# Attention of a macaron block: the row maxima of all four head classes in one VectorE operation, ahead of both subtractions

## The chip, the cores and the metric

The kernel runs on one core of a Trainium2 chip. The core has TensorE (PE: matrix products and transposes into PSUM), VectorE (DVE), ScalarE (ACT), GpSimd (POOL) and SyncE (SP, which issues DMAs). Each engine works through its own queue in order, and the engines meet only at semaphores. The metric is the time of one execution on the device in microseconds (us). Lower is better.

## What is computed

The reference is a transformer block in macaron form over 8192 tokens of 128 channels, all in float32: half a feed-forward step, attention, half a feed-forward step.

```python
x = x + 0.5 * ffn(layernorm(x))      # top-1 of 8 experts per token, 128 -> 512 -> 128, relu
x = x + attention(layernorm(x))
x = x + 0.5 * ffn(layernorm(x))

def attention(X):                     # X: 32 sequences x 256 tokens x 128 channels
    H, R, D = 16, 4, 8                # heads, classes, channels of a head
    # head h uses only the tokens t with t % 4 == h % 4: 64 of the 256 of a sequence
    scores = einsum('bsqhd,bskhd->bshqk', sq, sk) / sqrt(D)   # 64 x 64 for each head
    probs = softmax(scores, axis=-1)
    ctx = einsum('bshqk,bskhd->bsqhd', probs, sv)             # back to the tokens it came from
```

A class is the set of the four heads that use the same quarter of the tokens.

## The kernel before

The kernel has three stages. In the first feed-forward stage and in the last, the tokens are sorted by expert into tiles of 128 rows, and TensorE multiplies each of the 71 tiles of a stage with the weights of its expert (lines 1212 and 1223). Between the two lies the attention, and the change is there.

The attention runs over 16 chunks of 512 tokens (two sequences each). It is written as a software pipeline: every engine has a function `attention_step(j)`, called for j from -3 to 17, and one call works on several chunks at different depths. In step j,

- TensorE multiplies normalised input of chunk j+2 with the weights (L1260), transposes the input of chunk j+3 (L1158), makes the routing logits of chunk j-2 (L1178), the scores of chunk j+1 (L1286), transposes the probabilities of chunk j (L1297) and the attended values of chunk j-1 (L1308), transposes q and k of chunk j+2 (L1319), and multiplies the probabilities of chunk j with its values (L1330);
- VectorE divides the attended values of chunk j-1 by the sums (L1007, L1009), takes moments of chunk j-2 (L731), takes the row maxima of the scores of chunk j+1 (L1032) and subtracts them (L1034), places the values of chunk j+2 (L1053) and copies a transpose (L1059);
- ScalarE takes the exponentials of chunk j+1 (L668), and copies q and k out of PSUM (L656, L658), the probabilities' transposes (L650) and the projections (L639, L642);
- GpSimd adds the attended values to the input (L480), and in between scatters rows to their experts (L557).

After every fourth chunk VectorE also routes a group of four chunks for the last stage, over three steps: `take_logits` (L778), then, after the scores of the next chunk, `pick` (L802 to L816), which TensorE waits for in `rank` (L1188), then `place_rows` (L828 to L838), whose result (L838) the scatters of GpSimd wait for.

The scores of a chunk lie in the PSUM tensor `classes`, one bank for each of the four classes, in columns 0 to 255. The upper half of the first of these banks, columns 256 to 511, is `qkT`, where L1319 puts the transposes of q and k. So TensorE may write `qkT` only when VectorE has read the first two classes for the last time:

```python
                    if j + 1 >= 0:
                        pe.wait_ge(shifted, 2 * (j + 1) + 1)
```

`shifted` is raised by each of the two subtractions of a chunk. The wait above is for the first of the two, the one over classes 0 and 1. The scores of the following chunk, and the routing logits, wait for both. In `shift(s)`, `own()` is a wait of VectorE for its own earlier results.

The order on every engine is the order in which the program is written.

Of the kernel before, what the change touches and what calls it, by code (L numbers as in the profile page):

```python
# [7 lines left out]
ALU = mybir.AluOpType  # L8
ACT = mybir.ActivationFunctionType
AX = mybir.AxisListType  # L10
# [9 lines left out]
HEADS, HEAD_DIM, R = 16, 8, 4  # L20
CLASS_HEADS = HEADS // R
# [31 lines left out]
def macaron_kernel(nc, x, w_qkv, b_qkv, gate_w, gate_b, w1, b1, w2, b2, consts, out):  # L53
# [4 lines left out]
    CHUNKS = TOKENS // (P * R)  # L58
# [45 lines left out]
    SEQ = P // 2  # L104
# [90 lines left out]
    with ExitStack() as ctx:  # L195
        def sb(name, shape, dt=F32):
            return ctx.enter_context(nc.sbuf_tensor(name, shape, dt))
# [6 lines left out]
        classes = ctx.enter_context(nc.psum_tensor("classes", [P, R, 512], F32))  # L204
# [100 lines left out]
        row_max = sb("row_max", [P, R * CLASS_HEADS])  # L305
# [379 lines left out]
        def _(dve):  # L685
            count = [0]

            def done(ins):

                count[0] += 1  # L690
                return ins.then_inc(v_done, 1)

            def own():

                dve.wait_ge(v_done, count[0])
# [32 lines left out]
            def moments(use, c):  # L728

                for i in range(c * R, (c + 1) * R):  # L730
                    done(nc.vector.bn_stats(stats[use][:, i, :], x_sb[:, i, 0:D]))  # L731
# [40 lines left out]
            def take_logits(k):  # L772
                at, n = groups[k][0] * R, groups[k][1] * R
                dve.wait_ge(logits_done, sum(groups[k]) + k[0] * CHUNKS)
                if k[1]:
                    dve.wait_ge(logits_ready, k[1])
                own()
                done(nc.vector.tensor_tensor(raw[:, 0:n], logits_of(k), raw_x1[:, at:at + n, :], ALU.add))  # L778
                own()
                dve.sem_inc(logits_taken, 1)  # L780
# [39 lines left out]
            def place_rows(k):  # L820

                n = groups[k][1] * R
                t = slice(0, n)
                base = region_row if k[1] == 0 else next_row[phases[phase_no[k] - 1]][:]
                dve.wait_ge(ranks_done, phase_no[k] + 1)
                ranks = ranks_of(k).rearrange("p (t e) -> p t e", e=E)
                own()
                done(nc.vector.tensor_tensor(place[:, t], ranks[:, 0:n, :], per_expert(base, n), ALU.add))  # L828
                done(nc.vector.tensor_tensor(next_row[k][:], ranks[:, n, :], base, ALU.add))
                yield  # L830
                own()
                done(nc.vector.tensor_tensor(place[:, t], place[:, t], onehot[:, t], ALU.mult))
                yield
                own()
                done(nc.vector.tensor_reduce(rows_f[:, t], place[:, t], AX.X, ALU.add))
                yield
                own()
                nc.vector.tensor_copy(rows[k][:], rows_f[:, t]).then_inc(routed, 1)  # L838
                yield
# [84 lines left out]
            def whole(steps):  # L924
                for _ in steps:
                    pass
# [70 lines left out]
            def attention_step(j):  # L997

                if 0 <= j - 1 < CHUNKS:
                    n = j - 1  # L1000
                    dve.wait_ge(ctx_done, n + 1)
                    if n >= 2:
                        dve.wait_ge(att_T_done, n - 1)
                        dve.wait_ge(x2_ready, n - 1)
                    mine = attended[:, n % 2]
                    got = bank[6][:, 0:R * ROWS * PAIR].rearrange("p (w d) -> p w d", d=HEAD_DIM + 1)
                    done(nc.vector.reciprocal(inv_sum[:], got[:, :, HEAD_DIM]))  # L1007
                    own()
                    nc.vector.tensor_tensor(mine, got[:, :, 0:HEAD_DIM],  # L1009
                                            inv_sum[:].unsqueeze(2).to_broadcast([P, R * CLASS_HEADS, HEAD_DIM]),  # L1010
                                            ALU.mult).then_inc(ctx_used, 1)
                if 0 <= j - 2 < CHUNKS:
                    dve.wait_ge(x2_ready, j - 1)
                    moments("ffn1", j - 2)

                if 0 <= j + 1 < CHUNKS:
                    dve.wait_ge(scores_done, j + 2)

                placing = None
                for g in range(LAST[1]):  # L1020
                    seen = sum(groups[1, g])
                    if j == seen + 1:
                        take_logits((1, g))
                    if j == seen + 3:
                        placing = place_rows((1, g))
                        next(placing)

                def shift(s):
                    n = j + 1
                    sc = classes[:, 2 * s:2 * s + 2, 0:CLASS_HEADS * SEQ].rearrange("p r (h q) -> p r h q", q=SEQ)  # L1030
                    m = row_max[:, 8 * s:8 * s + 8].rearrange("p (r h) -> p r h", r=2)
                    done(nc.vector.tensor_reduce(m, sc, AX.X, ALU.max))  # L1032
                    own()
                    nc.vector.tensor_tensor(  # L1034
                        probs[:, n % 2, 2 * s:2 * s + 2, :].rearrange("p r (h q) -> p r h q", q=SEQ), sc,
                        m.unsqueeze(3).to_broadcast([P, 2, CLASS_HEADS, SEQ]), ALU.subtract).then_inc(shifted, 1)

                if 0 <= j + 1 < CHUNKS:
                    shift(0)
                if 0 <= j + 1 < CHUNKS:  # L1040
                    shift(1)
                if 0 <= j + 2 < CHUNKS:
                    n = j + 2
                    dve.wait_ge(qkv_scaled, n + 1)
                    for b in range(2):
                        s = slice(b * SEQ, (b + 1) * SEQ)
                        for h in range(2):
                            col = h * (HEAD_DIM + 1)

                            def pair(v):  # L1050
                                return v[s].rearrange("p r (w h d) -> p r w h d", h=2, d=HEAD_DIM)[:, :, :, h, :]

                            last = nc.vector.tensor_tensor(  # L1053
                                v_pairs[h * SEQ:(h + 1) * SEQ, n % V_SLOTS, :, :, b, col:col + HEAD_DIM],
                                pair(qkv[:, 2, :, :]), pair(bqkv_sb[:, :, 2 * CLASS_CH:]), ALU.add)
                    last.then_inc(v_ready, 1)
                if 0 <= j - 1 < CHUNKS:
                    dve.wait_ge(att_T_done, j)
                    nc.vector.tensor_copy(att_T[:], bank[0][:, 0:P]).then_inc(att_T_copied, 1)  # L1059
                if placing:  # L1060
                    whole(placing)
# [69 lines left out]
            for j in STEPS:  # L1131
                attention_step(j)
                for g in range(LAST[1]):
                    seen = sum(groups[1, g])
                    if j == seen + 2:
                        whole(pick((1, g)))
                if j == LIST_TURN:
                    whole(list_tiles((1, 0)))
# [269 lines left out]
```

## Time and profile before

| | us |
|---|---|
| median of 3 runs | 457.48 (457.43 to 460.05) |
| the profiled execution, its own time | 456.25 |
| its span, from the first to the last instruction | 454.4 |
| its attention stage, about | 193 to 302 |

The page of the profile gives for each engine the share of the span in which it was busy: TensorE 90%, ScalarE 74%, VectorE 70%, GpSimd 68%. These are means over stages with different limits; what an edit in the attention is worth is to be read from the attention's own rows. The granted clock of TensorE was 0.969 of full speed on average over the run.

### The profile page before, as it was taken

The page shows a single profiled execution, that of the slowest core. Times are in us where ns is not written, and L with a number is a line of the kernel's source. Part 1 is how long each engine was busy: PE and PEld are TensorE (multiplying, and loading weights), DVE is VectorE, ACT ScalarE, POOL GpSimd, SP SyncE. Part 2 cuts the span into 40 slices and gives each one's busy share as a digit, 9 for nine tenths or more (in the row PEclk, how much of TensorE's full clock was granted, in tenths as well). Part 3 has the DMA queues.
Part 4 walks back from the last instruction along what each step waited for, and adds up shares of the span by engine and source line. Part 5 has one row for each costly group of instructions (what it writes and reads, how often), then busy time and mean ns, then how long its engine had stood idle before and what let it go on. Part 6 is the DMA issues. An engine that isn't in the chain of part 4 may idle for free.

```text
span 454.4 us, 13379 instructions
## 1 busy us (share of the span) xinstructions
PE 410.3 (90%) x3915; PEld 389.4 (86%) x3915; DVE 315.9 (70%) x1234; ACT 335.1 (74%) x976; POOL 309.0 (68%) x359
## 2 busy tenths in 40 slices
PE   4999799999999999969988888839799999999993
PEld 4999699999999999957776666729799999999993
DVE  3679588986666666547989999876678655555551
ACT  2222298878888888689998878427688888888871
POOL 2357777777777777684040788878777776777764
PEclk9999999999999999989999999568999999999998
DMA  8991414442344215830000101021533315421110
GB/s 223 339 345 59 127 56 131 118 144 80 98 107 113 69 50 137 235 99 1 2 2 3 44 27 51 26 86 40 155 93 110 105 57 148 127 73 45 36 45 12
DMA packets 54245, 43.39 MB, mean 95 GB/s; under 512 B 9853, under 2 KB 48002, under 8 KB 54176
## 3 DMA queue, kind: packets, MB, share of 16 engines
q1 hardware_dynamic: 44816, 24.41, 20.5%
q0 software_dynamic: 8640, 17.52, 11.3%
q8 instruction: 35, 0.57, 0.5%
q10 hardware_dynamic: 720, 0.61, 0.5%
q14 instruction: 34, 0.28, 0.2%
HBM read 23.82 MB, written 19.62 MB: 96 GB/s over the span
## 4 chain that ended last, share of the span: by engine, by line
PE 75%; DVE 8%; POOL 7%; issue 3%; DMA 2%; ACT 2%; SPq 1%; POOLq 0%; DVEq 0%; ACTq 0%
PE classes L1223 27%; PE bank L1212 18%; PE classes L1212 9%; PE classes L1168 5%; PE bank L1158 4%; POOL sorted_rows L557 3%; PE bank L1202 3%; PE bank L1260 2%; DVE probs L1034 1%; PE bank L1330 1%; DMA x_sb<-in_x 1%; DVE row_max L1032 1%; POOL x_sb L513 1%; PE classes L1286 1%; DMA tile_rows<-sorted_rows 1%
## 5 line engine op out<-in xcount | busy, mean ns | idle before, releaser
L557 POOL DMA_INDIRECT sorted_rows<-x_sb,rows x128 | 124.9, 975 | 60.1 <-issue 23.2
L1223 PE MATMUL classes<-w_sb,hT 128*128 x1136 | 149.5, 275 | 0.4 <-DVE y_rows L965 0.4
L1223 PEld LDWEIGHTS classes<-w_sb,hT 128*128 128x128 f32 x1136 | 137.7, 192 | 0.6 <-issue 0.6
L596 ACT ACTIVATE hT<-bank,stage_w 128x128 f32<-128x128 f32 x380 | 108.9, 371 | 32.5 <-PE bank L1212 32.0
L1212 PE MATMUL bank<-xT,stage_w 128*128 128x128 f32 x760 | 102.1, 278 | 0.5 <-DVE xT L951 0.3
L614 ACT ACTIVATE stage_w<-w_pack 128x516 f32 x142 | 91.6, 649 | 5.5 <-DVEq L917 5.1
L1212 PEld LDWEIGHTS bank<-xT,stage_w 128*128 128x128 f32 x760 | 94.1, 195 | 0.9 <-issue 0.9
L565 POOL DMA_INDIRECT out_x<-y_rows,tile_rows x71 | 70.7, 996 | 25.9 <-issue 12.3
L565 POOL DMA_INDIRECT x<-y_rows,tile_rows x71 | 70.6, 994 | 24.4 <-issue 9.8
L951 DVE COPY xT<-bank 128x128 f32<-128x128 f32 x142 | 41.1, 290 | 65.7 <-PE bank L1202 64.8
L596 ACT ACTIVATE hT<-classes,stage_w 128x128 f32<-128x128 f32 x188 | 53.8, 371 | 17.1 <-PE classes L1212 17.1
L935 DVE TENSOR_SCALAR x_stage<-tile_rows 128x128 f32<-128x128 f32 x142 | 50.9, 363 | 4.6 <-DMA tile_rows<-sorted_rows 4.4
L965 DVE SCALAR_TENSOR_TENSOR y_rows<-classes,residual 128x128 f32<-128x128 f32 x142 | 41.3, 291 | 17.9 <-PE classes L1223 5.8
L1212 PE MATMUL classes<-xT,stage_w 128*128 128x128 f32 x376 | 50.8, 279 | 0.8 <-issue 0.8
L1212 PEld LDWEIGHTS classes<-xT,stage_w 128*128 128x128 f32 x376 | 46.6, 195 | 1.3 <-issue 1.3
L1202 PE MATMUL bank<-cst,x_stage 128*128 128x128 f32 x142 | 39.3, 280 | 7.6 <-DVE x_stage L935 7.6
L588 ACT ACTIVATE xc_T<-bank 128x512 f32<-128x512 f32 x32 | 19.9, 623 | 35.4 <-PE bank L1158 35.4
L957 DVE SCALAR_TENSOR_TENSOR residual<-w_pack,tile_rows 128x128 f32<-128x128 f32 x142 | 40.8, 288 | 4.3 <-issue 2.3
L1158 PE MATMUL bank<-cst,x_sb 128*128 128x128 f32 x128 | 27.9, 358 | 6.6 <-DMA x_sb<-in_x 6.4
L731 DVE BATCH_NORM_STATS2 stats_sb<-x_sb 128x6 f32<-128x128 f32 x128 | 27.2, 278 | 3.1 <-DMA x_sb<-in_x 2.5
L1168 PEld LDWEIGHTS classes<-gate_c,xc_T 128*128 128x128 f32 x128 | 29.2, 333 | 0.0
L1158 PEld LDWEIGHTS bank<-cst,x_sb 128*128 128x128 f32 x128 | 20.7, 196 | 8.9 <-issue 5.5
(132 smaller groups left out, 520.0 us busy)
## 6 DMA issues: line engine op xcount, KB each, us to landing
tile_rows<-sorted_rows SPq DMA_DIRECT2D x142, 68.0 KB
x_sb<-x SPq DMA_DIRECT2D x16, 268.0 KB, 5.7
x_sb<-in_x SPq DMA_DIRECT2D x16, 256.0 KB, 6.0
w_pack<-in_w SPq DMA_DIRECT2D x8, 256.0 KB, 5.8
sorted_rows<-x_sb,rows POOLq DMA_INDIRECT x128
w_sb<-in_w SPq DMA_DIRECT2D x8, 256.0 KB, 6.8
sorted_rows<-filler SPq DMA_DIRECT2D x17, 68.0 KB, 5.7
x<-y_rows,tile_rows POOLq DMA_INDIRECT x71
```

Source lines behind the costliest of these rows:

```text
L557: pool.indirect_dma_start(out=sorted_rows, out_offset=bass.IndirectOffsetOnAxis(ap=rows[k][:, t:t + 1], axis=0), in_=x_sb[:, groups[k][0] ...
L565: pool.indirect_dma_start(out=(x1, out)[f], out_offset=bass.IndirectOffsetOnAxis(ap=tile_no[:, s, :], axis=0), in_=y_rows[:, s, 0:(OUT_W, ...
L596: last = nc.scalar.activation(hT[:, n % HIDDEN, c, :], bank[n % HIDDEN][:, c * P:(c + 1) * P], ACT.Relu, bias=stage_w[:, n % WEIGHT_SLOTS, ...
L614: nc.scalar.activation(stage_w[:, n % WEIGHT_SLOTS, :], w_pack[:, bass.ds(expert[i], 1), 0:STAGED], ACT.Copy).then_inc(w_staged, 1)
L935: nc.vector.tensor_scalar(x_stage[:, n % DEEP, :], tile_rows[:, s, 0:D], tile_rows[:, s, C_MEAN:C_MEAN + 1], tile_rows[:, s, C_RSTD:C_RSTD ...
L951: nc.vector.tensor_copy(xT[:, n % DEEP, :], bank[6 + n % 2][:, 0:P]).then_inc(xT_copied, 1)
L965: nc.vector.scalar_tensor_tensor(out=y_rows[:, s, 0:D], in0=bank[4 + n % 2][:, 0:D], scalar=0.5, in1=residual[:, n % 3, :], op0=ALU.mult, ...
L1158: last = nc.tensor.transpose(bank[stream_bank(n)][:, r * P:(r + 1) * P], x_sb[:, c * R + r, 0:D], ident)
L1168: last = nc.tensor.matmul(logits_bank(k)[:, t * E:(t + 1) * E], xc_T[:, n % 2, r, :], gate_c[:], start=True, stop=True)
L1202: nc.tensor.transpose(bank[6 + n % 2][:, 0:P], x_stage[:, n % DEEP, :], ident).then_inc(xT_done, 1)
L1212: last = nc.tensor.matmul(bank[n % HIDDEN][:, c * P:(c + 1) * P], stage_w[:, w, c * P:(c + 1) * P], xT[:, n % DEEP, :], start=True, stop=True)
L1223: last = nc.tensor.matmul(bank[4 + n % 2][:, 0:D], hT[:, n % HIDDEN, c, :], w2_sb[:, bass.ds(expert[i], 1), c, :], start=(c == 0), stop=(c ...
```

## The change

The maxima of all four classes are taken by one operation with 1024 input columns and 16 results for each partition, ahead of both subtractions. The two subtractions stay as they are, one after the other.

```diff
+                def maxima():
+                    done(nc.vector.tensor_reduce(
+                        row_max[:].rearrange("p (r h) -> p r h", r=R),
+                        classes[:, :, 0:CLASS_HEADS * SEQ].rearrange("p r (h q) -> p r h q", q=SEQ), AX.X, ALU.max))
+                    own()
+
                 def shift(s):
                     n = j + 1
                     sc = classes[:, 2 * s:2 * s + 2, 0:CLASS_HEADS * SEQ].rearrange("p r (h q) -> p r h q", q=SEQ)
                     m = row_max[:, 8 * s:8 * s + 8].rearrange("p (r h) -> p r h", r=2)
-                    done(nc.vector.tensor_reduce(m, sc, AX.X, ALU.max))
-                    own()
                     nc.vector.tensor_tensor(
                         probs[:, n % 2, 2 * s:2 * s + 2, :].rearrange("p r (h q) -> p r h q", q=SEQ), sc,
                         m.unsqueeze(3).to_broadcast([P, 2, CLASS_HEADS, SEQ]), ALU.subtract).then_inc(shifted, 1)
 
                 if 0 <= j + 1 < CHUNKS:
+                    maxima()
                     shift(0)
-                if 0 <= j + 1 < CHUNKS:
                     shift(1)
```

The place on VectorE, chunk 7 (the step in which the first group is picked), before:

```order
721 L1032 TENSOR_REDUCE row_max<-classes 128x8 [waits scores_done]
722 L1034 TENSOR_TENSOR probs<-classes,row_max 128x512 [waits v_done]
723 L1032 TENSOR_REDUCE row_max<-classes 128x8
724 L1034 TENSOR_TENSOR probs<-classes,row_max 128x512 [waits v_done]
725 L1053 TENSOR_TENSOR v_pairs<-qkv,bqkv_sb 64x8x8 [waits qkv_scaled]
726 L1053 TENSOR_TENSOR v_pairs<-qkv,bqkv_sb 64x8x8 x3
727 L1059 COPY att_T<-bank 128x128 [waits att_T_done]
728 L802 TENSOR_REDUCE top<-logits 128x16 [waits logits_ready]
```

and with the change (`row_max` holds the maxima, `probs` the shifted scores, `v_done` is VectorE's wait for itself):

```order
714 L1029 TENSOR_REDUCE row_max<-classes 128x16 [waits scores_done]
715 L1038 TENSOR_TENSOR probs<-classes,row_max 128x512 [waits v_done]
716 L1038 TENSOR_TENSOR probs<-classes,row_max 128x512
717 L1057 TENSOR_TENSOR v_pairs<-qkv,bqkv_sb 64x8x8 [waits qkv_scaled]
718 L1057 TENSOR_TENSOR v_pairs<-qkv,bqkv_sb 64x8x8 x3
719 L1063 COPY att_T<-bank 128x128 [waits att_T_done]
720 L802 TENSOR_REDUCE top<-logits 128x16 [waits logits_ready]
```

One maximum and one wait for VectorE's own result are gone; the first subtraction now stands behind a maximum of twice the size, the second directly behind the first. All 16 chunks have this pattern.

On TensorE no instruction moves. Here stands what its queue holds around the wait on `shifted`, from the scores of chunk 3 (`classes<-k_by_head,q_T`) to those of chunk 4, before; with the change only the line numbers differ:

```order
989 L1286 MATMUL classes<-k_by_head,q_T 64x256 [waits shifted,k_ready,q_ready]
990 L1286 MATMUL classes<-k_by_head,q_T 64x256 x7
991 L1297 MATMUL bank<-cst,probs 128x128 [waits exp_done,ctx_used]
...
995 L1308 MATMUL bank<-cst,attended 128x128 [waits att_T_copied,xc_copied,ctx_used]
996 L1319 MATMUL classes<-cst,qkv 128x128 [waits q_ready,k_ready,shifted,qkv_scaled]
997 L1319 MATMUL classes<-cst,qkv 128x128
998 L1330 MATMUL bank<-v_pairs,probsT 64x18 [waits probsT_copied,v_ready]
...
1002 L1260 MATMUL bank<-wqkv_c,xc_T 128x104 [waits qkv_scaled,xc_copied]
1003 L1260 MATMUL bank<-wqkv_c,xc_T 128x104 x3
1004 L1158 MATMUL bank<-cst,x_sb 128x128 [waits att_T_copied,xc_copied,x_loaded6]
1005 L1158 MATMUL bank<-cst,x_sb 128x128 x3
1006 L1178 MATMUL classes<-gate_by_class,att_T 128x32 [waits att_T_copied,shifted]
1007 L1286 MATMUL classes<-k_by_head,q_T 64x256 [waits shifted,k_ready,q_ready]
```

The wait of row 996 is for the first subtraction, and rows 998 to 1007 are queued behind it.

## Rows read from the trace of the kernel before

**Rows 1.** The page: the chain that ended last, its shares by engine.

```profile
PE 75%; DVE 8%; POOL 7%; issue 3%; DMA 2%; ACT 2%; SPq 1%; POOLq 0%; DVEq 0%; ACTq 0%
```

**Rows 2.** The chain in order of time, one step: start, length, what.

```profile
226.18 0.70 PE classes L1286 x16
...
226.90 0.70 DVE row_max L1032
...
227.63 0.70 DVE probs L1034
...
228.42 0.41 PE classes L1319 x2
228.84 1.04 PE bank L1330 x32
229.88 1.07 PE bank L1260 x8
...
231.71 0.70 PE classes L1286 x16
```

**Rows 3.** Timeline of that step: start, length, engine, line; in brackets idle before.

```profile
228.24 0.68 DVE L1032 TENSOR_REDUCE row_max<-classes 128x8 f32<-128x512 f32 x1
228.42 0.41 PE L1319 MATMUL classes<-cst,qkv 128*128 128x128 f32 x2 [0.38 <-DVE probs L1034]
228.95 0.69 DVE L1034 TENSOR_TENSOR probs<-classes,row_max 128x512 f32<-128x512 f32 x1
229.56 0.91 DVE L1053 TENSOR_TENSOR v_pairs<-qkv,bqkv_sb 64x64 f32<-64x64 f32 x4
230.99 0.29 DVE L1009 TENSOR_TENSOR attended<-bank,inv_sum 128x128 f32<-128x128 f32 x1
```

**Rows 4.** Line 1034's own view, all chunks: who waited for it (us, times).

```profile
  PE classes L1319: 5.1, 9
```

**Rows 5.** Timeline, first subtraction and L1319 of chunks 0, 1 and 2.

```profile
200.03 0.69 DVE L1034 TENSOR_TENSOR probs<-classes,row_max 128x512 f32<-128x512 f32 x1
201.00 0.69 PE L1319 MATMUL classes<-cst,qkv 128*128 128x128 f32 x2 [1.79 <-ACT raw_x L642]
206.62 0.41 PE L1319 MATMUL classes<-cst,qkv 128*128 128x128 f32 x2 [0.60 <-issue]
211.03 0.69 DVE L1034 TENSOR_TENSOR probs<-classes,row_max 128x512 f32<-128x512 f32 x1
211.89 0.41 PE L1319 MATMUL classes<-cst,qkv 128*128 128x128 f32 x2
```

**Rows 6.** Timeline, chunks 7 to 9 and 14: VectorE, TensorE and GpSimd.

```profile
242.32 0.29 DVE L802 TENSOR_REDUCE top<-logits 128x16 f32<-128x128 f32 x1
250.47 0.69 PE L1286 MATMUL classes<-k_by_head,q_T 32*64 32x256 f32 x16
250.77 1.09 POOL L557 DMA_INDIRECT sorted_rows<-x_sb,rows  x1 [5.83 <-DVE rows L838]
251.69 0.67 DVE L1032 TENSOR_REDUCE row_max<-classes 128x8 f32<-128x512 f32 x1
281.03 0.69 PE L1286 MATMUL classes<-k_by_head,q_T 32*64 32x256 f32 x16
281.98 0.29 DVE L778 TENSOR_TENSOR raw<-classes,raw_x 128x128 f32<-128x128 f32 x1
```

**Rows 7.** Timeline, the end of the attention: GpSimd and VectorE meet.

```profile
290.90 0.46 POOL L536 TENSOR_TENSOR logits<-logits,gate_b_sb 128x128 f32<-128x128 f32 x1
290.94 0.28 DVE L1059 COPY att_T<-bank 128x128 f32<-128x128 f32 x1
291.39 0.29 DVE L802 TENSOR_REDUCE top<-logits 128x16 f32<-128x128 f32 x1 [0.17 <-POOL logits L536]
```

**Rows 8.** Windows: length, busy time of PE, PEld, DVE, ACT, POOL; then TensorE's granted clock.

```profile
243.00:244.00 1.00, 0.24 (x4) 0.13 (x3) 0.93 (x4) 1.00 (x6) 0.00 (x0) 1.00 0.00 0
286.00:287.00 1.00, 0.52 (x2) 0.50 (x2) 0.94 (x6) 1.00 (x3) 0.83 (x4) 0.63 0.18 61
```

## The prediction

> **What bounds the kernel now.** I read the page's chain first. It gives TensorE 75% of the span and VectorE 8% [rows 1], so VectorE decides in some places only, and the next question is whether the maxima and subtractions are among them. The chain in order of time answers that for a step of the attention [rows 2]: scores of chunk 5 at 226.18, the first maximum at 226.90, the first subtraction at 227.63, the transposes of q and k (L1319) at 228.42, then TensorE's own queue up to the scores of chunk 6 at 231.71. The loop takes 5.53 us, and only the first maximum and the first subtraction of VectorE stand in it; the second pair does not. The timeline shows the same from TensorE's side: L1319 starts after 0.38 us of idle time that the subtraction ended [rows 3]. Over all chunks that is so 9 times, 5.1 us together [rows 4]. L1319 starts 0.79 us after its subtraction did (227.63 to 228.42 [rows 2]); by that measure it waits for it in 4 more places, one of them the L1319 at 206.62 whose idle 0.60 us is booked as issue [rows 5]. So of the 15 chunks behind whose scores an L1319 comes, 13 have the first subtraction as the last release.
>
> Elsewhere in the attention VectorE's own queue is the chain: where it picks a group (after the subtractions of chunk 7 it starts that at 242.32 [rows 6]) and where it places rows. There the end of the second subtraction counts, not of the first.
>
> **What the change does to one chunk.** Before, from the start of the first maximum: first subtraction at 0.73 (226.90 to 227.63 [rows 2]), second maximum at 1.34, second subtraction at 2.05, next operation at 2.66 (229.56 - 226.90 [rows 3]). Three numbers come out of that: an operation over 512 columns whose follower waits for its result takes the queue for 0.72 or so, one whose follower does not wait 0.61, and its own length is 0.69.
>
> The new maximum has 512 columns more. The trace has no VectorE operation of 1024 columns here, so I bound the price. From a 128-column operation (0.29, the last of [rows 3]) to a 512-column one (0.69) it is 0.40 us for 384 columns, 0.53 for 512. The upper end is a whole second operation, 0.69. A lower end below zero is excluded, because the operation reads all the columns of the old one and as many again; nothing here shows a faster rate. I take 0.53, since two sizes of the same engine give it.
>
> - First subtraction: 0.73 + 0.53 = 1.26 instead of 0.73, so **0.53 later**.
> - Second subtraction: 1.26 + 0.61 = 1.87 instead of 2.05, and the queue is free at 2.48 instead of 2.66, so **0.18 earlier**. That is what one operation less is worth.
>
> Nothing is added on other engines. L1319 carries its delay to everything queued behind it on TensorE (L1330, L1260, L1158, L1178, the next scores) and to ScalarE, whose q and k copies wait for it.
>
> **The sum, chunk by chunk.**
>
> - Chunks 1, 3, 4, 5, 6, 9, 10: L1319 waits for the first subtraction, and the next chunk starts from TensorE. 7 x 0.53 = +3.73.
> - Chunk 0: the subtraction starts at 200.03, and L1319 could start at 200.82; it waits for ScalarE until 201.00 [rows 5]. Now 201.35: +0.35.
> - Chunk 2: 211.03 + 0.79 = 211.82 against 211.89 [rows 5]. Of 0.53, 0.07 is hidden: +0.46.
> - Chunk 7, where the pick follows on VectorE (242.32 [rows 6]): the path runs through the second subtraction, the pick and the rank. -0.18. TensorE reaches the rank 0.53 later, at about its old idle time's end: in the window 243 to 244 it was busy 0.24 of 1.00 us [rows 8], which covers 0.53. Chunk 11 is the same: -0.18.
> - Chunk 8: the scores of chunk 9 end at 250.47 + 0.69 = 251.16, and VectorE could take them at 251.26; it comes at 251.69 from its own queue [rows 6]. Now TensorE's end is 251.79 and VectorE's 251.51: the chain changes to TensorE, +0.10. Chunk 12 is built alike: +0.10.
> - Chunk 13: scores of chunk 14 start at 281.03, and VectorE could take its next operation at 281.82, does so at 281.98 [rows 6]: 0.53 less 0.16, +0.37.
> - Chunks 14 and 15: no projection is left for TensorE to do, and VectorE's queue leads to the next pick at 291.39: 2 x -0.18 = -0.36.
> - At that pick two paths meet. GpSimd, which scatters rows without a pause worth the name from 250.77 on [rows 6], delivers its logits at 290.90 + 0.46 = 291.36, and VectorE is through with its copy at 290.94 + 0.28 = 291.22, ready at about 291.25 [rows 7]. So 0.14 of VectorE's delay is hidden: -0.14. GpSimd's own start moves with VectorE's path up to chunk 8, and from there VectorE falls behind it.
>
> Sum: 3.73 + 0.35 + 0.46 - 0.36 + 0.20 + 0.37 - 0.36 - 0.14 = **+4.25 us**. Behind the pick everything hangs on it (rank, placing, the list of tiles, the loads of the last stage), so this goes to the end of the run in full. The span of 454.4 becomes 458.7, the profiled execution's own 456.25 becomes 460.5; the median shown is 1.23 above the profiled one, so the forecast is 457.48 + 4.25 = **461.7 us**.
>
> With 0.69 in place of 0.53 the ten places at which the first subtraction counts in full or in part pay 0.16 each more, the two switching ones (chunks 8 and 12) as well, 1.9 us, and the four gains of 0.18 shrink to 0.02, another 0.6: 464.3.
>
> **Rivals.**
>
> *The clock.* TensorE will wait some 0.91 us ahead of L1319 where it waited 0.38. Its granted clock falls from 2.4 to 1.2 GHz at about 286.3 (0.63 on average in the window from 286), with TensorE busy for 0.52 us of that window; yet it is full in the window from 243, with TensorE busy for 0.24 us [rows 8]. If it fell once more, TensorE's work from L1319 to the next scores, 3.29 us [rows 2], would go at about 1.7 times the length (L1319 took 0.69 at 201.00, and 0.41 at 206.62 [rows 5]), 2.3 us more: 464.0. Against it: per loop TensorE still has its 5.15 us of work (5.53 less 0.38) in 6.06. The same mechanism can work the other way by a microsecond, if the fall at 286.3 comes later against the work.
> The Trainium skill, TensorE: Matmul & The Clock Gate, Part 1: The HAM clock gate, says that the throttled state is the default and that activity releases it. By that rule a sparser attention risks the fall, as this rival has it; the window at 243 shows that such a gap alone did not bring one.
>
> *Part of the delay is hidden.* If the path through chunks 9 to 15 had slack against GpSimd's that the trace hides, or ScalarE ended some of the waits, only chunks 0 to 7 would count: 0.35 + 0.53 + 0.46 + 4 x 0.53 - 0.18 = +3.3, 460.8, and half of that if more steps are bound by other engines, 459.1. Against it: 0.14 us is all the slack at the meeting point.
>
> *The other side: faster.* The queue of VectorE is what counts in every step, and one operation less is worth 0.18 each: 16 x -0.18 = -2.9, 454.6. Its place is the second subtraction of every chunk, for which the next chunk's scores wait too; its point is where the ten delays of chunks 0 to 6, 9, 10 and 13 no longer outweigh the gains of the other six: with d for the delay of the first subtraction, 10 d - 0.41 (what the old waits of chunks 0, 2 and 13 hide) - 6 x 0.18 - 0.14 = 0, so d = 0.16, a maximum of 1024 columns in 0.85 us. For it: VectorE is busy for most of each step. Against it: 13 of 15 waits of L1319 end with the first subtraction.
> The Trainium skill, VectorE: DVE Perf Modes, Rules for kernel authors, says to minimise the number of operations, not of semaphores. By that rule this edit is a gain, and this rival's 454.6 is its time; the trace agrees only in that the queue is free 0.18 sooner.
>
> *It doesn't do what it says.* If the single maximum cost no more than the half one, the first subtraction would stand still and the second come 0.71 earlier (0.18 + 0.53), in the six chunks (7, 8, 11, 12, 14, 15) where VectorE's queue is the chain: -4.3, 453.2. The step from 128 to 512 columns speaks against it, and no row for it.
>
> **How the numbers follow.** The forecast's mechanism at about its size has 0.62, a fall of the clock or the dearer maximum 0.18, partly hidden 0.13, faster or no effect 0.07. About 1% (4.6 us, so above 462.05 or below 452.9) is what a measurement of this kernel can tell from no change; the forecast lies just inside it. Clock phase and rounding spread it by about 1 us either way, so of its 0.62 I put 0.24 above the line; with the 0.18 that makes 0.42 for slower. Faster by over 1% needs more than the full gain of the third rival: 0.03. The rest is 0.55. The range has to take in 459.1 and 464.3, with a little room for the clock's phase at the top: 458.2 to 465.0; below it lies what is left of the rivals on the other side.
>
> **What the profile will show.** The maximum of 1024 columns at 1.21 to 1.24 us, 16 of them. L1319's idle time (now four lines further down) of about 0.9 us in chunks 3, 4, 5 and 7, released by the subtraction. The loop of chunks 3 to 6 at 6.06 us instead of 5.53. The scores of chunk 9 about 3.8 us later than 250.47 (3.3 from chunks 0 to 7 and 0.5 from chunk 8), and GpSimd no longer the releaser of the last pick in the attention, VectorE being late by about 1 us. L1319 at 0.41 us up to chunk 14, as a sign of the full clock. The prediction is wrong if the loop stays at 5.53 (then L1319 did not wait for this), if the clock falls in between, or if the last stage, which starts later, makes up for it.

## The result, and the profile after

The changed kernel takes 464.28 us in the median of 4 runs (463.33 to 464.68) against 457.86 for the kernel before (4 runs, 457.43 to 460.05). The ratio is 1.0134, 95% interval 1.0109 to 1.0159. It is slower by 6.4 us. The forecast was 461.7, a loss of 4.25. The profiled execution has a span of 462.9 us against 454.4.

The forecast of VectorE's own queue came true. First the wide maximum's own view (the line is now 1029), then the timeline of chunk 4, in the columns of [rows 3].

```profile
L1029 DVE TENSOR_REDUCE row_max<-classes x16: 1212/1224/1226, 200.3 to 297.7; 128x16 f32<-128x1024 f32 x16
```

```profile
223.06 0.69 PE L1290 MATMUL classes<-k_by_head,q_T 32*64 32x256 f32 x16
...
223.85 1.22 DVE L1029 TENSOR_REDUCE row_max<-classes 128x16 f32<-128x1024 f32 x1 [0.91 <-PE classes L1290]
...
225.11 1.29 DVE L1038 TENSOR_TENSOR probs<-classes,row_max 128x512 f32<-128x512 f32 x2
...
225.91 0.41 PE L1323 MATMUL classes<-cst,qkv 128*128 128x128 f32 x2 [0.73 <-DVE probs L1038]
...
226.32 0.91 DVE L1057 TENSOR_TENSOR v_pairs<-qkv,bqkv_sb 64x64 f32<-64x64 f32 x4
...
228.94 0.69 PE L1290 MATMUL classes<-k_by_head,q_T 32*64 32x256 f32 x16
```

The maximum takes 1.22 us. The first subtraction starts 1.26 us behind its start, as forecast, and the values' placing 2.47 (2.66 before [rows 2, 3]). L1323, the old L1319, starts 2.06 us behind it, where it was 1.52.

Three things are not as forecast. TensorE idles 0.73 us ahead of L1323, not about 0.9. The loop of these chunks is 5.88 us (223.06 to 228.94), not 6.06. And the granted clock does not stay full. The same four windows of both traces, columns as in [rows 8] (the clock is the first of the last three numbers); first the kernel before, then the changed one:

```profile
208.00:228.00 20.00, 18.93 (x260) 14.87 (x256) 17.21 (x52) 19.56 (x58) 3.48 (x5) 1.00 0.01 2
228.00:248.00 20.00, 16.90 (x253) 13.57 (x253) 18.11 (x56) 16.87 (x49) 6.65 (x13) 1.00 0.01 2
248.00:268.00 20.00, 17.71 (x258) 14.45 (x255) 18.32 (x58) 18.32 (x53) 14.58 (x21) 1.00 0.08 26
268.00:286.00 18.00, 13.99 (x221) 10.98 (x219) 16.78 (x53) 14.30 (x43) 14.69 (x20) 1.00 0.16 54
```

```profile
208.00:228.00 20.00, 17.09 (x257) 13.82 (x258) 15.91 (x47) 17.55 (x52) 4.29 (x4) 1.00 0.01 2
228.00:248.00 20.00, 17.02 (x224) 13.81 (x224) 15.22 (x45) 16.46 (x48) 6.65 (x13) 0.90 0.01 2
248.00:268.00 20.00, 16.54 (x235) 13.61 (x235) 16.84 (x53) 15.40 (x46) 9.99 (x18) 0.93 0.08 26
268.00:286.00 18.00, 15.31 (x189) 12.76 (x188) 13.09 (x43) 13.48 (x39) 14.99 (x17) 0.78 0.11 37
```

Between 208 and 286 us TensorE's clock is full throughout in the kernel before. In the changed one it falls to 1.2 GHz four times: by windows of one microsecond, within those that begin at 233, 247, 267 and 281 (there until 288). The timeline shows a fall from the work's side, at chunk 6:

```profile
233.17 1.52 PE L1264 MATMUL bank<-wqkv_c,xc_T 128*128 128x104 f32 x8
...
234.48 1.06 PE L1162 MATMUL bank<-cst,x_sb 128*128 128x128 f32 x4
...
235.74 1.16 PE L1290 MATMUL classes<-k_by_head,q_T 32*64 32x256 f32 x16
```

One step earlier the same three took 1.14, 0.60 and 0.69 us. From chunk 5's scores to chunk 6's it is 6.80 us and not 5.88.

Where the time went, by the starts of the scores in the timeline, each counted from chunk 0's scores in its own trace (198.51 and 199.55):

| | before | changed | difference |
|---|---|---|---|
| scores of chunk 5 | 27.60 | 29.39 | +1.8 |
| scores of chunk 9 | 51.96 | 57.13 | +5.2 |
| scores of chunk 15 | 88.51 | 97.34 | +8.8 |
| the attention's last pick | 92.88 | 100.78 | +7.9 |
| the end of the span | 255.89 | 263.35 | +7.5 |

Chunk 0's scores themselves came 1.04 us later in the changed kernel's profiled execution; the edit does not touch what lies ahead of them, so that part of the difference between the spans is not counted as its work. The loss stands in the attention, and most of it in chunks 5 to 15, where the falls are.

### The profile page after: what moved, and what is told of

It is laid out like the page before. It is cut to its first block, busy times and chain, and to the rows that moved or that the text cites. A ratio compares the mean times of both kernels' runs of the same rounds, so it can differ in the third digit from the quotient of the medians.

```text
span 462.9 us, 13363 instructions
## 1 busy us (share of the span) xinstructions
PE 414.8 (90%) x3915; PEld 394.0 (85%) x3915; DVE 312.7 (68%) x1218; ACT 335.5 (72%) x976; POOL 308.5 (67%) x359
## 4 chain that ended last, share of the span: by engine, by line
PE 81%; DVE 9%; issue 3%; DMA 2%; ACT 1%; SPq 1%; POOLq 0%; POOL 0%; DVEq 0%; ACTq 0%
PE classes L1227 27%; PE bank L1216 18%; PE classes L1216 9%; PE bank L1162 5%; PE classes L1172 4%; PE bank L1264 4%; PE bank L1206 3%; PE bank L1334 3%; DVE row_max L1029 3%; PE classes L1290 3%; DVE probs L1038 2%; PE bank L1301 2%; DMA x_sb<-in_x 1%; PE classes L1323 1%; DMA tile_rows<-sorted_rows 1%
## 5 line engine op out<-in xcount | busy, mean ns | idle before, releaser
L1162 PE MATMUL bank<-cst,x_sb 128*128 128x128 f32 x128 | 29.4, 374 | 6.4 <-DMA x_sb<-in_x 6.4
L1029 DVE TENSOR_REDUCE row_max<-classes 128x16 f32<-128x1024 f32 x16 | 19.6, 1223 | 15.2 <-PE classes L1290 14.7
L1162 PEld LDWEIGHTS bank<-cst,x_sb 128*128 128x128 f32 x128 | 22.8, 210 | 7.2 <-issue 5.0
```

The lines of the kernel that those rows point to most:

```text
L1162: last = nc.tensor.transpose(bank[stream_bank(n)][:, r * P:(r + 1) * P], x_sb[:, c * R + r, 0:D], ident)
```

## Experiments

Eleven more runs were made, in three groups: ten edited kernels, and the changed kernel once more. Each is compared with runs of the kernel before on the same chip; the ratio to those is given with its 95% interval. The theories named in the expectations: A is that the longer idle time of TensorE brings its clock down, B that the later release alone makes the loss, C that the kernel before had a hidden wait that the change took away.

### The changed kernel, TensorE's idle time filled

```diff
                     pe.wait_ge(qkv_scaled, j + 3)
+                    if j + 1 >= 3:
+                        for _ in range(6):
+                            nc.tensor.transpose(bank[1][:, 0:P], w_pack[:, 0, 0:P], ident)
                     if j + 1 >= 0:
                         pe.wait_ge(shifted, 2 * (j + 1) + 1)
```

> The changed kernel, with six more transposes of TensorE ahead of L1319's wait for the first subtraction, from chunk 3 on. They write a PSUM bank that nobody reads at that time, so they change no result; they only fill about 0.67 of the 0.73 us in which TensorE idles there. Theory A (the clock): in the changed kernel's trace the granted clock fell to 1.2 GHz around 234, 248, 268 and 282 to 288, and each fall stretched TensorE's work by 1 to 2 us; the cause is the longer idle time. Filled, the falls between 206 and 286 should be gone and the time drop by 3 to 5 us, to 459.5 to 461.5, though no wait gets shorter. Theory B (the delay of the release alone makes the loss, the falls come by chance of the moment or from elsewhere): falls remain, 463.5 to 465.

Measured: 460.68 us (9 runs), ratio 1.0073 (1.0055 to 1.0091), where the changed kernel had 1.0134 (1.0109 to 1.0159). There are more instructions on the engine that carries the chain, and the time is 3.6 us less than 464.28. The windows of this kernel:

```profile
208.00:228.00 20.00, 18.81 (x272) 15.39 (x273) 15.92 (x47) 17.86 (x51) 4.75 (x6) 1.00 0.01 2
228.00:248.00 20.00, 18.92 (x277) 15.41 (x275) 16.59 (x51) 17.82 (x53) 6.90 (x14) 1.00 0.01 2
248.00:268.00 20.00, 18.52 (x263) 15.10 (x248) 17.16 (x50) 16.58 (x48) 12.39 (x18) 1.00 0.08 27
268.00:286.00 18.00, 16.87 (x250) 13.99 (x249) 16.46 (x53) 14.96 (x44) 14.46 (x18) 1.00 0.14 48
```

All falls in that stretch are gone and the loss is about halved, as theory A had it. The loop is 5.86 us (222.70 to 228.56), so the filling took away none of the 0.33 that the release costs. Its last pick again starts late for GpSimd's sake:

```profile
293.70 0.46 POOL L536 TENSOR_TENSOR logits<-logits,gate_b_sb 128x128 f32<-128x128 f32 x1
294.19 0.29 DVE L802 TENSOR_REDUCE top<-logits 128x16 f32<-128x128 f32 x1 [0.56 <-POOL logits L536]
```

Counted from chunk 0's scores (199.25) that pick starts at 94.94, 2.1 us behind the kernel before and 5.8 ahead of the changed one. At the end of the span (459.5) only 3.1 of those 5.8 us are left, 260.25 against 263.35. By windows of one microsecond the clock of the filled kernel stays at 1.2 GHz from 294 to 316 without a break; in the changed one it is there from 281 to 289, 302 to 306 and 308 to 320. No run settles whether that is what takes 2.7 us back.

### Control: the same filling in the kernel before

Three transposes in place of six, in the kernel before.

> Control: the kernel before with three such transposes in the same place (0.33 us of 0.38 us idle). Theory A: its clock was full there already, so nothing to win, within 0.5 us of before; a gain of 1 us at most from the stretch after 286, where the clock does fall. Theory B: the same, or a loss of up to 1 us if the transposes get in the way. If filling helped both kernels by the same amount, the clock would not explain the difference between them.

Measured: 456.79 us (11 runs), ratio 0.9997 (0.9981 to 1.0013). Filling is no gain of its own: it helps the kernel whose clock was falling, and not the one whose clock was full. What it gives the changed kernel is the price of the falls.

### Both half maxima first

```diff
                 def maxima():
-                    done(nc.vector.tensor_reduce(
-                        row_max[:].rearrange("p (r h) -> p r h", r=R),
-                        classes[:, :, 0:CLASS_HEADS * SEQ].rearrange("p r (h q) -> p r h q", q=SEQ), AX.X, ALU.max))
+                    for s in range(2):
+                        done(nc.vector.tensor_reduce(
+                            row_max[:, 8 * s:8 * s + 8].rearrange("p (r h) -> p r h", r=2),
+                            classes[:, 2 * s:2 * s + 2, 0:CLASS_HEADS * SEQ].rearrange("p r (h q) -> p r h q", q=SEQ),
+                            AX.X, ALU.max))
                     own()
```

> The order of the change without its merging: both half-size maxima first, then both subtractions. By the rows of before the first subtraction starts at 1.34 us (0.73 before, 1.26 in the changed kernel), the second at 1.95 (2.05, 1.87), and the queue is free at 2.56 (2.66, 2.48). Theory A and the sum of the prediction: the order is the loss, the merging a small gain, so this one is the slowest of the three, 464.5 to 466.5. Rival (something in the one wide maximum over four banks costs): as fast as before or near it, 458 to 461.

Measured: 464.84 us (4 runs), ratio 1.0194 (1.0130 to 1.0258). The order alone, with no wide operation in it, brings the whole loss; the interval doesn't tell it from the changed kernel. Its loop is 5.94 us (223.37 to 229.31), 0.06 longer than with the wide operation. Its clock fell as in the changed kernel too (mean 0.960 in the profiled run).

### The kernel before, with one copy moved into VectorE's own wait

```diff
                     done(nc.vector.tensor_reduce(m, sc, AX.X, ALU.max))
+                    if s == 1:
+                        copy_attended()
                     own()
```

`copy_attended` holds the wait for `att_T_done` and the copy of L1059, which no longer stands behind the values' placing.

> The kernel before with one move: the copy of the attended values' transpose (L1059) stands between the second maximum and the second subtraction, where VectorE waits for its own result, and no longer behind the values' placing. Theory C: in the kernel before, L1158 waited for that copy, unseen because the idle time is short, so that TensorE's path from L1319 to the next scores took 3.22 us where it takes 3.03 in the changed kernel. With the copy early that wait is gone and VectorE's queue is 0.11 us shorter a chunk: the loop goes from 5.53 to 5.34, and the time by 1.5 to 2.5 us, to about 456. Rival (the 0.19 us come from something else, as from ScalarE's copies being ready earlier): loop 5.53 as before, at most 0.7 us gained in the steps where VectorE's queue is the chain.

Measured: 455.87 us (10 runs), ratio 0.9977 (0.9956 to 0.9999), 1.2 us less than before where 1.5 to 2.5 were expected. The loop is 5.34 us, as theory C had it. Three chains in order of time show the hidden wait: the kernel before, the changed one, and this one, each with TensorE's last pieces ahead of the scores.

```profile
229.88 1.07 PE bank L1260 x8
230.95 0.62 PE bank L1158 x4
231.57 0.14 PE classes L1178 x2
```

```profile
227.36 1.07 PE bank L1264 x8
228.43 0.44 PE bank L1162 x4
228.87 0.14 PE classes L1182 x2
```

```profile
223.83 1.07 PE bank L1266 x8
224.90 0.44 PE bank L1164 x4
225.33 0.14 PE classes L1184 x2
```

The four transposes of the next input took 0.62 us of the chain before and 0.44 in the other two. Their row in the order of TensorE's queue lists `att_T_copied` among its waits. Before, the copy stood at the end of VectorE's chunk, and TensorE came for it just then. The timeline before:

```profile
222.89 0.41 PE L1319 MATMUL classes<-cst,qkv 128*128 128x128 f32 x2 [0.38 <-DVE probs L1034]
224.97 0.29 DVE L1059 COPY att_T<-bank 128x128 f32<-128x128 f32 x1
...
230.50 0.29 DVE L1059 COPY att_T<-bank 128x128 f32<-128x128 f32 x1
230.94 0.63 PE L1158 MATMUL bank<-cst,x_sb 128*128 128x128 f32 x4
...
267.45 0.63 PE L1158 MATMUL bank<-cst,x_sb 128*128 128x128 f32 x4 [0.16 <-DVE att_T L1059]
```

and the same copy in the changed kernel, with the L1323 ahead of it:

```profile
225.91 0.41 PE L1323 MATMUL classes<-cst,qkv 128*128 128x128 f32 x2 [0.73 <-DVE probs L1038]
227.26 0.29 DVE L1063 COPY att_T<-bank 128x128 f32<-128x128 f32 x1
```

Only at 267.45 does the profile show idle time for this wait; elsewhere the time of the matmuls before it reaches up to it. In the changed kernel the wait is gone, for two reasons that add up: VectorE's queue brings the copy 0.18 us sooner behind the maximum's start, and TensorE, released later, comes for it 0.53 later. Counted from the start of L1319 or L1323, the copy starts at 2.08 before and at 1.35 changed. So TensorE gets the whole hidden wait back, 0.18 to 0.19 us a chunk; that this is also the size of VectorE's gain is chance.

In this run the clock fell at 272, where it is full before, and what chunks 9 to 15 gained did not come out: VectorE stands 0.85 us at the last pick until GpSimd has delivered its logits. The fall is worth noting for theory A. This kernel idles less ahead of the wait than the kernel before, 0.20 us in the loop, but the last such gap before the fall is a long one, with a pick in that step:

```profile
262.73 0.41 PE L1325 MATMUL classes<-cst,qkv 128*128 128x128 f32 x2 [0.20 <-DVE probs L1041]
...
270.47 0.41 PE L1325 MATMUL classes<-cst,qkv 128*128 128x128 f32 x2 [1.11 <-issue]
```

### The moved copy, with filling

The last kernel with three filling transposes a chunk.

> The kernel before with the copy of the attended values' transpose between the second maximum and the second subtraction, and with three transposes of TensorE ahead of L1319's wait. Theory A and C together: in the run with the copy alone the loop was 5.34 us, but the clock fell once more, around 272; with the filling it should not, so the 1.2 us gained there become 2 to 3: 454 to 455.5. Rival (the fall at 272 cost nothing, since VectorE's queue was the chain there): as with the copy alone, ratio 0.997 to before.

Measured: 456.59 us (12 runs), ratio 1.0005 (0.9977 to 1.0034). The expectation of 454 to 455.5 missed. The fall at 272 is gone and the clock is full from 205 until 289, the loop is 5.33, and the scores of chunk 15 start at 284.14 where it was 287.02 before, but the last pick waits for GpSimd:

```profile
289.44 0.45 POOL L536 TENSOR_TENSOR logits<-logits,gate_b_sb 128x128 f32<-128x128 f32 x1
289.93 0.29 DVE L802 TENSOR_REDUCE top<-logits 128x16 f32<-128x128 f32 x1 [1.73 <-POOL logits L536]
```

Of 2.9 us gained up to chunk 15, 1.46 are left at the pick (289.93 against 291.39 [rows 7]); and by the end the span is 454.4, the same as before. What takes the rest behind the pick was not looked for.

### L1319 waiting for the second subtraction, before and changed

```diff
-        qkT = bank[2][:, 256:256 + 2 * P]
+        qkT = bank[5][:, 256:256 + 2 * P]
...
+                    if j + 1 < 0:
+                        pe.wait_ge(y_summed, WORK)
                     if j + 1 >= 0:
-                        pe.wait_ge(shifted, 2 * (j + 1) + 1)
+                        pe.wait_ge(shifted, 2 * (j + 1) + 2)
```

`qkT` now lies in the bank of the last class. The part left out adds ten filling transposes ahead of the wait from chunk 3 on, and the wait for `y_summed` makes the steps ahead of the first scores wait for the first feed-forward stage.

> The kernel before with the transposes of q and k put into the bank of the last class, so that L1319 waits for the second subtraction of a chunk instead of the first; ten filling transposes ahead of the wait keep TensorE busy. By the rows of before L1319 goes from 1.52 to 2.84 us behind the first maximum's start, so the loop from 5.53 to about 6.66 (L1158's wait falls away), and the time by 10 to 15 us, to 467 to 472. It is the base for the next kernel.

> The same move in the changed kernel: L1319 waits for the second subtraction. Theory (what the change costs is the later first subtraction, and only because L1319 waits for it): here the release comes 0.18 us earlier than in its base, so the very same edit is a gain, 0.15 to 0.2 in each of 15 chunks, 2 to 3 us less than the base. Rival (the wide maximum itself, or its span over four banks, slows something): equal to the base or slower.

Measured: 473.48 us for the base (4 runs, ratio 1.0367, 1.0332 to 1.0401), above the 467 to 472 expected, and 468.88 with the change (4 runs, ratio 1.0244, 1.0214 to 1.0273), a larger gain than the 2 to 3 expected. Base, then changed, the scores of two chunks in the full clock:

```profile
235.63 0.69 PE L1286 MATMUL classes<-k_by_head,q_T 32*64 32x256 f32 x16
...
242.27 0.69 PE L1286 MATMUL classes<-k_by_head,q_T 32*64 32x256 f32 x16
```

```profile
233.57 0.69 PE L1290 MATMUL classes<-k_by_head,q_T 32*64 32x256 f32 x16
...
240.03 0.69 PE L1290 MATMUL classes<-k_by_head,q_T 32*64 32x256 f32 x16
```

The loops are 6.64 and 6.46. The same edit that loses 6.4 us in the kernel as it is wins 4.6 where the second subtraction is the release. In the two traces it is 2.85 us at the last pick of the attention, counted from chunk 0's scores (108.55 and 105.70), and 0.18 in 15 chunks is 2.7. The rest was not followed up; in both traces the clock fell twice or more between 200 and 224, at different places. So it is neither the wide operation nor its four banks that cost something, but which of its results TensorE waits for.

### The changed kernel again

> The changed kernel once more, on the chip of these runs, to show that the falls of the clock come back. Theory A: ratio to before 1.011 to 1.016, and two to four falls between 206 and 295 us, though perhaps at other places. Rival (the four falls were of one execution): ratio 1.007 or less, no fall in between.

Measured: 465.32 us (4 runs), ratio 1.0169 (1.0141 to 1.0197). The falls are back, within the windows that begin at 228, 241, 262, 269 and 286; that is one more than the two to four expected, and the ratio lies just above the 1.011 to 1.016 expected. Over its four runs the mean granted clock was 0.945 to 0.955; over 17 runs of the kernel before beside it, 0.966 to 0.973 in all but one (0.958).

### Filling at the end of the attention too

In all three: 36 transposes in the step behind the last probabilities, and 20 behind the attention.

```diff
+                if j == CHUNKS:
+                    pe.wait_ge(qkv_scaled, CHUNKS)
+                    for _ in range(36):
+                        nc.tensor.transpose(bank[1][:, 0:P], w_pack[:, 0, 0:P], ident)
```

> The kernel with the copy between the second maximum and the second subtraction and three filling transposes a chunk, and now also 36 and 20 such transposes at the attention's end, where TensorE idles for about 4 and 2 us ahead of the last stage and then starts that stage at 1.2 GHz (its first tile takes 2.04 us where a later one takes 1.06). Theory A: the last stage starts at the full clock, its first four tiles end 1.5 to 3 us sooner, 453 to 455, faster than the kernel before by 0.4 to 1%. Rival (the first tiles are bound by the loads and VectorE, or the transposes come too late or too early to matter): as without them, 456 to 457.

> The kernel before with the three transposes a chunk and the same filling at the end: no change of VectorE's order. Theory A: 1 to 2.5 us less than before, 454.5 to 456. It is also the base for the next kernel.

> The changed kernel with six transposes a chunk and the same filling at the end. Here the clock is held up in both, so its distance to its base is what the order of VectorE's operations costs by itself. By the traces (loop 5.86 against 5.53, and the last pick bound by GpSimd) that is 2 to 2.5 us, 457 to 458.5. The prediction's sum without the clock was 4.25, 459 to 460.

| kernel | median of 12 runs | ratio to before |
|---|---|---|
| before, filled (base) | 457.38 | 0.9985 (0.9960 to 1.0010) |
| before, copy moved, filled | 456.64 | 0.9976 (0.9955 to 0.9997) |
| changed, filled | 460.36 | 1.0057 (1.0035 to 1.0079) |

All three expectations missed: 453 to 455 for the moved copy (its rival's 456 to 457 came true), 454.5 to 456 for the base, 457 to 458.5 for the changed kernel. The filling did what it should to the clock: the last stage's first tile takes 1.13 us on TensorE and not 2.04.

```profile
307.52 2.04 PE L1212 MATMUL classes<-xT,stage_w 128*128 128x128 f32 x8 [0.22 <-issue]
```

```profile
307.44 1.13 PE L1218 MATMUL classes<-xT,stage_w 128*128 128x128 f32 x8 [0.32 <-issue]
```

The first line is of the kernel before, the second of the one with the moved copy. It hardly moved the time. With the moved copy TensorE then stands nearly still around 318 to 320, until the rows of a tile have come by DMA, and the clock falls there:

```profile
318.00:320.00 2.00, 0.16 (x2) 0.00 (x0) 0.00 (x0) 1.91 (x6) 1.39 (x3) 1.00 0.55 142
320.00:322.00 2.00, 1.16 (x6) 0.98 (x7) 1.77 (x8) 0.00 (x0) 1.63 (x2) 0.90 0.67 188
322.00:324.00 2.00, 2.00 (x12) 2.00 (x11) 1.97 (x11) 0.00 (x0) 1.45 (x2) 0.50 0.61 148
```

The changed kernel with its clock held up is 3.0 us behind its base (460.36 - 457.38), 0.7%; in the first group it was 3.9 (460.68 - 456.79). The profiled run of this changed kernel has one fall inside the loop, around 215 to 219. That fall began ahead of the first filling, which stands in chunk 3's step:

```profile
217.66 1.15 PE L1290 MATMUL classes<-k_by_head,q_T 32*64 32x256 f32 x16
...
219.78 0.82 PE L1323 MATMUL bank<-cst,w_pack 128*128 128x128 f32 x6
```

So it does not show that the filling failed. The expectation for this kernel was too low by 2: its base came out 1.4 above the upper end of what was expected of it, and the distance between the two was 3.0 and not 2 to 2.5. The moved copy came out faster than both kernels by 0.2%, with an interval that just excludes no change, in two of its three versions; the third, with filling but not at the end, has a ratio of 1.0005.

## Why the prediction was right and where it was wrong

The direction, the place and VectorE's side of the mechanism were right: the first subtraction comes 0.53 us later (1.26 against 0.73), the second earlier (1.86 against 2.05 for its start: 225.11 + 1.29 - 0.69 is 225.71), and L1319 waits for the first. The pair with the late release shows that this matters, by turning the sign. The prediction also named a fall of the clock as a sign that it is wrong, and the clock fell.

Three steps missed:

- **"7 x 0.53", and with it the other chunks that go through TensorE.** Each of chunks 3 to 6 costs 0.32 to 0.35 without a fall (5.88 against 5.53), not 0.53. The prediction took L1319 as the only place where VectorE is waited for in the loop and everything behind it as TensorE's own time. Row 1004 of the order ahead lists `att_T_copied`, a second place: 0.18 to 0.19 us of waiting that a later L1319 uses up. The moved copy showed it. It also accounts for the idle time of 0.73 and not 0.91: the scores come that much sooner behind L1323, but the attended values' transpose behind them does not (1.81 us behind the scores' start, 224.87 - 223.06, where it was 1.63, 227.74 - 226.11). The two kernels filled in the first group, neither with a fall between 208 and 286, give the sum step by step, by the starts of the scores (the forecast's terms joined where it counts from maximum to maximum):

| chunks | forecast | measured, filled |
|---|---|---|
| 0 and 1 | +0.88 | +0.69 |
| 2 | +0.46 | +0.34 |
| 3 to 6 | +2.13 | +1.31 |
| 7 and 11 | -0.36 | -0.41 |
| 8 and 9 | +0.63 | +0.24 |
| 10 | +0.53 | +0.30 |
| 12 and 13 | +0.47 | +0.20 |
| 14, 15 and the pick | -0.50 | -0.75 |
| all, to the last pick | +4.25 | +1.92 |

Nearly everywhere that TensorE carries the chain, about 0.2 a chunk is missing, outside the seven too. The times of the filled pairs differ by more than 1.92, by 3.0 and 3.9 us; where the rest arises was not followed. (In the base of the third group the pick stands at 92.96 from chunk 0's scores, in that of the first at 93.02, so the 1.92 does not hang on one execution of the base.)

- **"So 0.14 of VectorE's delay is hidden".** With the clock held, VectorE waits there for GpSimd in both kernels (0.56 us in the filled changed kernel), so the slack was larger than the 0.14 taken. In the changed kernel itself VectorE was late as forecast, by 1.8 us (300.33 against 298.51) instead of 1, but the falls made it so.
- **The clock as a rival with 0.18 for one fall.** It was about half of the loss: 6.4 and 8.2 us in two measurements, of which 3.0 to 3.9 remain with the clock held (460.36 against 457.38, and 460.68 against 456.79). The prediction set 5.15 us of work in 6.06 against it, and one window in which TensorE stood nearly still without a fall. That was an argument about averages. The idle time ahead of L1319 grew from 0.32 to 0.38 up to 0.73 in chunks 3, 4, 5 and 7, and lies between 0.74 and 1.5 in most of the others from 6 on (0.46 to 1.08 before), and the traces have four and five falls, each adding about a microsecond or more (6.80 against 5.88). The Trainium skill, TensorE: Matmul & The Clock Gate, Part 1: The HAM clock gate, has the throttled state as the default which activity releases. The filled kernel agrees, with more work on TensorE, no fall between 208 and 286, and 3.6 us less.

The forecast of 461.7 thus holds a sum that was too large, by 2.3 us in the filled traces and by 0.4 to 1.3 in the filled times, and nothing for a clock that cost about 3 to 5 us (the ratios of 1.0134 and 1.0169, less 1.0073 and 1.0057). That the number came near is luck: the two misses partly cancel. The range reached up to 465.0 for one fall or a dearer maximum; the maximum was not dearer, and there were four falls. The second measurement of the changed kernel, 465.32 us on another chip, lies just above it.

The third rival, faster, with the rule to minimise the number of operations (the Trainium skill, VectorE: DVE Perf Modes, Rules for kernel authors), fell here, and the measurement decides: one operation less made the queue 0.18 us shorter, and the kernel 6.4 us slower. Where TensorE waits for the second result, the same edit wins.

## What to carry to other kernels

Ask of each result of a queue who waits for it and whether it gets earlier or later; merging two operations here made the last result 0.18 us earlier and the first one 0.53 later. List every semaphore of each instruction in the loop, also of those that show no idle time, before a stretch is taken as an engine's own. Where a change lengthens TensorE's idle time in a loop that repeats, price the falls of its clock as part of the sum; a handful of transposes into a free bank ahead of the wait shows what they cost, if the same filling is also put into the kernel before.

## What the runs showed of the hardware

- A maximum of VectorE over four PSUM banks goes at the rate of one over two: 1.22 us for 1024 columns, 0.69 for 512 (0.53 for 512 more).
- In the changed kernel, where TensorE idled 0.73 us or more in a loop of 5.88 ahead of one wait, its granted clock fell to 1.2 GHz four and five times between 208 and 290 us. With six transposes in that gap it did not fall from chunk 3's filling to 286 in either profiled run. The kernel before, with 0.38 us idle in its loop of 5.53 and single gaps of 0.77 to 1.08, kept the full clock up to 286; the kernel with the moved copy, with 0.20 in a loop of 5.34 and single gaps up to 1.11, fell once, at 272. So the length of that one gap does not by itself tell the kernels apart, and what does was not found.
- A wait of TensorE for a copy of VectorE, 0.18 to 0.19 us in every loop, showed as idle time only once (0.16 us at 267.45); in the chain it is four transposes of 0.62 us instead of 0.44.
- Keeping the clock up ahead of the last stage nearly halved the first tile's time on TensorE (2.04 to 1.13 us) and moved the time hardly at all (456.59 and 456.64 us with the moved copy, without and with that filling). One later stop, of 2 us at 318, was for rows that came by DMA.
